# Scan stage: ssm projection computed transposed, silu folded into the bank reads, and side tasks in another order of slots

## What was changed

The ssm projection is computed as 64 x 256 (features on partitions), with `x_proj` as the stationary operand. Its mean squares come from a matrix product with a constant 64 x 64 matrix of group averages, its inverse roots from ScalarE (Square, Ln, Exp), and one VectorE instruction applies roots and weights; copy, square, sums and scale on VectorE, the power on GpSimd and the two transposes go. ScalarE applies Silu as it reads the banks of the convolution and of z, pair by pair, and loads the exp and ln table again after each. The two norm applications of x and the scale of the out-projection's norm move from VectorE to ScalarE, with a small VectorE instruction for the shift. The gated product is written over z in place of xc. `PLAN` and `BEHIND` are new.

```diff
--- before.py
+++ after.py
@@ -772,23 +772,24 @@
     PLAN = {
         0: [("out_part", 0), ("norm", 0)], 1: [("dt", 2), ("out_part", 1), ("y", -1), ("norm_apply", 0)],
         2: [("out_part", 2), ("turn", 0)], 3: [("out", 0), ("turn", 1)], 4: [("x_first", 0)],
-        5: [("dt", 3), ("x", 0), ("y", 0), ("out_apply", 0)], 6: [("out_part", 4), ("conv_first", 0)],
-        7: [("out_part", 5), ("conv", 0)], 8: [("x_first", 1)], 9: [("dt", 4), ("x", 1), ("y", 1)],
-        10: [("conv_first", 1)], 11: [("conv", 1)], 12: [("out_part", 6), ("x_first", 2)],
-        13: [("out", 1), ("dt", 5), ("x", 2), ("y", 2)], 14: [("conv_first", 2)],
-        15: [("conv", 2), ("x_first", 3)], 16: [("x", 3)], 17: [("dt", 6), ("conv_first", 3), ("y", 3)],
-        18: [("conv", 3)], 19: [("silu_x", 0), ("out_apply", 1)], 20: [("ssm_first", 0)],
-        21: [("dt", 7), ("ssm", 0), ("y", 4)], 22: [("z_first", 0)], 23: [("z", 0)], 24: [("ssm_apply", 0)],
-        25: [("turn_ssm", 0), ("y", 5)], 26: [("dt", 8), ("z_first", 1)], 27: [("z", 1)],
-        28: [("z_first", 2)], 29: [("dt", 9), ("z", 2), ("y", 6)], 30: [("z_first", 3), ("z", 3)],
-        31: [("silu_z", 0)],
+        5: [("dt", 3), ("x", 0), ("y", 0)], 6: [("conv_first", 0)], 7: [("conv", 0), ("out_scale", 0)],
+        8: [("x_first", 1), ("out_apply", 0)], 9: [("dt", 4), ("x", 1), ("y", 1)],
+        10: [("conv_first", 1)], 11: [("conv", 1)], 12: [("x_first", 2)],
+        13: [("dt", 5), ("x", 2), ("y", 2)], 14: [("conv_first", 2)], 15: [("conv", 2)],
+        16: [("x_first", 3)], 17: [("dt", 6), ("x", 3), ("y", 3)], 18: [("conv_first", 3)],
+        19: [("conv", 3)], 20: [("out_part", 4)],
+        21: [("ssm_first", 0), ("ssm", 0), ("dt", 7), ("y", 4)], 22: [("ssm_mean", 0), ("out_part", 5)],
+        23: [("out_part", 6)], 24: [("ssm_apply", 0), ("z_first", 0)],
+        25: [("z", 0), ("out", 1), ("y", 5)], 26: [("dt", 8), ("z_first", 1)], 27: [("z", 1)],
+        28: [("z_first", 2)], 29: [("dt", 9), ("z", 2), ("y", 6), ("out_scale", 1)],
+        30: [("z_first", 3), ("z", 3), ("out_apply", 1)], 31: [("out_store", 0)],
     }
     SLOTS = DC * G
 
 
     AHEAD = {"pool": 3, "act": 2, "dve": 0, "pe": 0, "sp": 0}
-    BEHIND = {"act": {"turn": 1, "z": 1, "conv": 1, "turn_ssm": 1, "dt": 1}, "dve": {"ssm": 1, "out": 1},
-              "pool": {"ssm": 1, "out": 2, "dt": 1}, "pe": {}, "sp": {}}
+    BEHIND = {"act": {"turn": 1, "x": 1, "z": 1, "conv": 1, "ssm": 1, "ssm_mean": 1, "dt": 1},
+              "dve": {"out": 2}, "pool": {"out": 3, "dt": 1}, "pe": {}, "sp": {}}
     assert DC == 8 and TC == 2 and N % G == 0
     TASKS = {engine: [[] for _ in range(SLOTS)] for engine in AHEAD}
...
     front = [task for slot in range(SLOTS) for task in PLAN.get(slot, [])
-             if task[0] in ("turn", "x", "conv", "z", "ssm", "turn_ssm")]
+             if task[0] in ("turn", "x", "conv", "z", "ssm", "ssm_mean")]
...
-        rms_inv = sb("rms_inv", [P, TC, 4])
+        rms = sb("rms", [RBC, L])
...
             batches("sp", sp, lambda t, j, g: None, {
-                "norm": norm, "turn_ssm": turn_ssm, "out": out})
+                "norm": norm, "ssm_apply": share_rows, "out": out, "out_store": out_store})
...
+            X.memset(rms_eps[:], RMS_EPS).then_inc(consts_ready, 1)
+            X.memset(group_mean[:], 0.0).then_inc(consts_ready, 1)
+            pool.wait_ge(consts_ready, 5)
+            X.memset(group_mean[0:R, 0:R], 1.0 / R).then_inc(consts_ready, 1)
+            X.memset(group_mean[R:RBC, R:RBC], 1.0 / N).then_inc(consts_ready, 1)
+            pool.wait_ge(consts_ready, 7)
+            X.affine_select(out=group_mean[R:RBC, R:R + N], in_=group_mean[R:RBC, R:R + N], compare_op=ALU.is_ge,
+                            fill=0.0, base=N - 1, pattern=[[0, N]], channel_multiplier=-1).then_inc(consts_ready, 1)
+            pool.wait_ge(consts_ready, 8)
+            X.affine_select(out=group_mean[R:RBC, R + N:RBC], in_=group_mean[R:RBC, R + N:RBC], compare_op=ALU.is_ge,
+                            fill=0.0, base=-N, pattern=[[0, N]], channel_multiplier=1).then_inc(consts_ready, 1)
...
 
                 b, parity = t
                 if j == 0:
-                    pool.wait_ge(z_ready, b + 1)
+                    pool.wait_ge(front_read, b * NF + NF)
                 pool.wait_ge(y_skip, b * DC + j + 1)
-                X.tensor_tensor(xc[:, parity, j, :], xc[:, parity, j, :], z[:, parity, j, :], ALU.mult)\
+                X.tensor_tensor(z[:, parity, j, :], xc[:, parity, j, :], z[:, parity, j, :], ALU.mult)\
                     .then_inc(y_ready, 1)
...
+            def norm_apply(t, n):
+
+                b, _ = t
+                act.wait_ge(shift_x, b + 1)
+                for k in range(TC):
+                    last = A.activation(x_in[:, k, :], x_in[:, k, :], ACT.Identity,
+                                        bias=shift[:, k:k + 1], scale=rstd[:, k:k + 1])
+                last.then_inc(xn_ready, 1)
+
+            def out_scale(t, k):
+                b, _ = t
+                normed = out_bank(b, k)[:, 0:H]
+                act.wait_ge(shift_out, b * TC + k + 1)
+                A.activation(normed, normed, ACT.Identity, bias=out_shift[:], scale=out_rstd[:])\
+                    .then_inc(out_normed, 1)
+
             def bank_full(b, task):
                 act.wait_ge(front_done, b * NF + FRONT[task] + 1)
 
@@ -1096,39 +1120,37 @@
                 b, parity = t
                 first_use(act, t)
                 bank_full(b, ("conv", i))
-                wait(act, y_used, (b - 2) * (DC // 2) + i + 1)
+                wait(act, y_ready, (b - 1) * DC)
                 bank = side_bank(b, ("conv", i))
                 for k in range(2):
                     j = 2 * i + k
-                    last = A.activation(xc[:, parity, j, :], bank[:, k * L:(k + 1) * L], ACT.Identity,
+                    last = A.activation(xc[:, parity, j, :], bank[:, k * L:(k + 1) * L], ACT.Silu,
                                         bias=conv_b[:, j:j + 1])
                 last.then_inc(front_read, 1)
+                A.preload_act_table_set(exp_and_ln)
 
             def z_part(t, i):
                 b, parity = t
                 bank_full(b, ("z", i))
+                wait(act, y_used, (b - 2) * (DC // 2) + i + 1)
                 bank = side_bank(b, ("z", i))
-                A.copy(z[:, parity, 2 * i:2 * i + 2, :], bank[:, 0:2 * L].rearrange("p (k l) -> p k l", k=2))\
-                    .then_inc(front_read, 1)
-
-            def silu_x(t, n):
-                b, parity = t
-                act.wait_ge(front_read, b * NF + FRONT["conv", DC // 2 - 1] + 1)
-                A.activation(xc[:, parity, :, :], xc[:, parity, :, :], ACT.Silu).then_inc(xc_ready, 1)
+                A.activation(z[:, parity, 2 * i:2 * i + 2, :], bank[:, 0:2 * L].rearrange("p (k l) -> p k l", k=2),
+                             ACT.Silu).then_inc(front_read, 1)
                 A.preload_act_table_set(exp_and_ln)
 
-            def silu_z(t, n):
-                b, parity = t
-                act.wait_ge(front_read, b * NF + NF)
-                A.activation(z[:, parity, :, :], z[:, parity, :, :], ACT.Silu).then_inc(z_ready, 1)
-                A.preload_act_table_set(exp_and_ln)
-
-            def turn_ssm(t, n):
-                b, parity = t
-                first_use(act, t)
-                bank_full(b, ("turn_ssm", 0))
-                A.activation(rbcT[:, parity, :], side_bank(b, ("turn_ssm", 0))[0:RBC, 0:L], ACT.Copy, scale=norm_w[:])\
-                    .then_inc(front_read, 1)
+            def ssm_square(t, n):
+                b, _ = t
+                bank_full(b, ("ssm", 0))
+                A.activation(rms[:], side_bank(b, ("ssm", 0))[0:RBC, 0:L], ACT.Square).then_inc(front_read, 1)
+
+            def ssm_root(t, n):
+
+                b, _ = t
+                bank_full(b, ("ssm_mean", 0))
+                A.activation(rms[:], side_bank(b, ("ssm", 0))[0:RBC, L:2 * L], ACT.Ln, bias=rms_eps[:])\
+                    .then_inc(ssm_rms, 1)
+                act.wait_ge(ssm_rms, b * 2 + 1)
+                A.activation(rms[:], rms[:], ACT.Exp, scale=-0.5).then_inc(ssm_rms, 1)
 
...
                 b, _ = t
                 dve.wait_ge(rstd_x, b + 1)
                 dve.sem_inc(pace, 1)
-                for k in range(TC):
-                    after(V.tensor_scalar(x_in[:, k, :], x_in[:, k, :], mean_var[:, k, 0:1], rstd[:, k:k + 1],
-                                          ALU.subtract, ALU.mult))
-                dve.sem_inc(xn_ready, 1)
+                after(V.scalar_tensor_tensor(shift[:], mean_var[:, :, 0], -1.0, rstd[:], ALU.mult, ALU.mult))
+                dve.sem_inc(shift_x, 1)
                 if isinstance(b, int) and b == 0:
-                    dve.wait_ge(consts_ready, 4)
...
-            def ssm_part(t, n):
-
-                b, _ = t
-                dve.wait_ge(front_done, b * NF + FRONT["ssm", 0] + 1)
```

(132 more changed lines are left out.)

3 lines of the change are left out of this document (1 added, 2 removed).

## The program it belongs to

```python
proj = hidden_states @ in_proj_w                    # 512 -> 2 x 1024
x, z = jnp.split(proj, 2, axis=-1)
...
xc = conv_b[None, :, None]                          # causal conv, 4 taps
for k in range(K):
    xc = xc + conv_w[None, :, k:k + 1] * xp[:, :, k:k + Lq]
xc = jax.nn.silu(xc)
ssm_p = jnp.einsum('bdl,ed->ble', xc, x_proj_w)     # 1024 -> 64
dt_r = rmsnorm(ssm_p[..., :R], dt_ln_w)             # R = 32
Bm = rmsnorm(ssm_p[..., R:R + N], B_ln_w)           # N = 16
Cm = rmsnorm(ssm_p[..., R + N:], C_ln_w)
dt = jax.nn.softplus(jnp.einsum('blr,dr->bdl', dt_r, dt_proj_w) + dt_bias[None, :, None])
A = -jnp.exp(A_log)
ys = _selective_scan(xc, dt, A, Bm, Cm)             # h = exp(dt A) h + dt B x;  y = C h, 16 states per channel
y = (ys + D_param[None, :, None] * xc) * jax.nn.silu(z)
return jnp.einsum('bdl,hd->blh', y, out_proj_w)
```

## The kernel as it stood

| | before |
|---|---|
| time, median of 3 | 1974.34 us |
| profiled execution, its time | 1968.41 us |
| profiled execution, span | 1966.6 us |
| PE busy | 1696.2 us (86%) |
| DVE busy | 1537.9 us (78%) |
| ACT busy | 898.9 us (46%) |
| POOL busy | 896.6 us (46%) |

### One profiled run, no edit

One profiled execution on the slowest core, in us unless ns is written; L12 is line 12 of the kernel. 1 busy time (PEld: TensorE's weight loads), 2 busy tenths in 40 slices (PEclk: granted clock), 3 DMA queues, 4 the chain that ended last, 5 costly groups with the idle time before them and its releaser, 6 DMA issues. The chain is left out here.

```text
span 1966.6 us, 22163 instructions
## 1 busy us (share of the span) xinstructions
PE 1696.2 (86%) x6418; PEld 1139.4 (58%) x6418; DVE 1537.9 (78%) x2341; ACT 898.9 (46%) x1914; POOL 896.6 (46%) x686
## 2 busy tenths in 40 slices
PE   8999999999944889898998898898898898765797
PEld 4454445444423667676676677677576677542653
DVE  5778877788853198988988888989889989895555
ACT  3243434334301366646646656656656556551311
POOL 1111111111110267666657657667667667772111
PEclk9999999999966899899999999999999999998889
DMA  8000100000002200300200300202103002001201
GB/s 294 18 27 17 33 17 17 32 16 22 11 11 74 96 2 1 108 1 12 108 1 11 110 0 22 98 0 74 47 1 104 15 11 97 0 22 47 85 27 59
DMA packets 40014, 86.05 MB, mean 44 GB/s; under 512 B 8336, under 2 KB 9616, under 8 KB 39888
## 3 DMA queue, kind: packets, MB, share of 16 engines
q1 hardware_dynamic: 39888, 84.60, 12.3%
HBM read 71.75 MB, written 12.85 MB: 43 GB/s over the span
## 5 line engine op out<-in xcount | busy, mean ns | idle before, releaser
L1009 POOL TENSOR_TENSOR c_state<-c_dtx,c_B_all 128x1024 f32<-128x1024 f32 x256 | 600.8, 2357 | 113.8 <-PE c_y L1276 109.2
L1170 DVE TENSOR_TENSOR_SCAN c_decay<-c_decay,c_state 128x1024 f32<-128x1024 f32 x256 | 586.5, 2291 | 82.3 <-ACT c_decay L1072 44.7
L1276 PE MATMUL c_y<-c_state,c_ident 128*128 128x256 f32 x2048 | 515.6, 397 | 126.5 <-DVE c_state L1172 126.5
L1072 ACT ACTIVATE c_decay<-c_dt,c_A_neg 128x256 f32<-128x256 f32 x1024 | 426.1, 464 | 261.7 <-DVE c_state L1172 257.4
L1276 PEld LDWEIGHTS c_y<-c_state,c_ident 128*128 128x128 f32 x2048 | 394.5, 197 | 219.2 <-DVE c_state L1172 152.0
L1172 DVE TENSOR_TENSOR c_state<-c_decay,c_C_all 128x1024 f32<-128x1024 f32 x256 | 313.4, 1224 | 8.8
L1305 PE MATMUL c_front<-c_xnT,c_in_proj 128*128 128x256 f32 x976 | 237.2, 388 | 16.1 <-ACT c_xc L1103 11.2
L1305 PEld LDWEIGHTS c_front<-c_xnT,c_in_proj 128*128 128x128 f32 x976 | 183.9, 193 | 60.7 <-issue 16.0
L681 PE MATMUL a_down_bank<-a_w_down,a_actT 128*128 128x512 f32 x352 | 163.4, 614 | 4.1 <-ACT a_actT L595 4.1
L639 PE MATMUL a_mm<-a_w_up,a_xnT 128*128 128x512 f32 (+1 forms) x384 | 155.1, 554 | 0.0
L639 PE MATMUL a_mm<-a_w_gate,a_xnT 128*128 128x512 f32 (+1 forms) x384 | 153.2, 556 | 2.0 <-ACT a_xnT L542 2.0
(11 more groups left out here) (243 smaller groups left out, 1882.3 us busy)
## 6 DMA issues: line engine op xcount, KB each, us to landing
c_B_all<-bc_rows SPq DMA_DIRECT2D x32, 512.0 KB, 7.8
c_C_all<-bc_rows SPq DMA_DIRECT2D x32, 512.0 KB, 8.6
a_x_in<-x SPq DMA_DIRECT2D x16, 256.0 KB, 2.8
c_in_proj<-in_proj SPq DMA_DIRECT2D x2, 2048.0 KB, 15.3
a_x_res<-x SPq DMA_DIRECT2D x16, 256.0 KB, 2.7
x_after_router<-a_x_out SPq DMA_DIRECT2D x16, 256.0 KB, 2.1
c_x_in<-x_after_router SPq DMA_DIRECT2D x8, 512.0 KB, 10.9
c_x_res<-x_after_router SPq DMA_DIRECT2D x8, 512.0 KB, 11.2
```

The source lines that it names most:

```text
L1009: X.tensor_tensor(state[:, g, :].rearrange("p (n l) -> p n l", n=GN), a, B_all[:, parity, g * GN:(g + 1) * GN, :], ALU.mult).then_inc(inpu ...
L1072: last = A.activation(decay[g % 2][:, n, :], dt[:, j % 2, :], ACT.Exp, scale=A_neg[:, j, g * GN + n:g * GN + n + 1])
L1170: V.tensor_tensor_scan(hidden, hidden, state[:, g, :], 0.0, ALU.mult, ALU.add).then_inc(scanned, 1)
L1276: last = T_.matmul(y_bank[j % 2][:, 0:L], ident[:], state[:, g, n * L:(n + 1) * L], start=(g == 0 and n == 0), stop=(g == G - 1 and n == G ...
```

## Timing with the edit

Change in run time: -3.4%.

| | before | after |
|---|---|---|
| time, median | 1974.44 us (1964.24 to 1978.55, 4 runs) | 1905.59 us (1904.27 to 1909.18, 4 runs) |
| profiled execution, span | 1966.6 us | 1902.5 us |
| first scan of VectorE starts | 680.4 us | 675.6 us |
| last scan of VectorE starts | 1785.9 us | 1723.3 us |

The kernel is 69 us faster; the ratio is 0.966, with a 95% interval of 0.963 to 0.969. Of the 64.1 us between the two spans, 57.8 us lie between the first scan and the last, 4.8 us before the first, and 1.5 us behind the last. So what counts is the length of a batch.

What follows compares the result with a forecast made beforehand. VectorE (123.7 us) and TensorE (126.0 us) were nearly even per 140 us batch, TensorE becoming the floor; 5 + 6 + 3.8 - 5, about 10 us, cut to 7.5, over 8 batches 60 us: 1915 us, range 1880 to 1955.

Steps and rivals of the forecast that it cites:

- 5 us of VectorE work less per batch: Scan stage, VectorE: norm applications, scalings and the ssm projection's chain leave, small instructions of about 1 us replace them; 5 us less.
- 6 us per batch of waiting for decays go: Scan's wait for decays, which ScalarE starts late behind its copy of x: about 6 us per batch saved, copy one slot later.
- 3.8 us per batch of waiting for the output statistics go: Output statistics' wait for the out-projection, 24.3 us in all, 3.8 us per batch: saved by going a slot later.
- 5 us per batch for the silus in pairs: ScalarE: six more silu blocks per batch, each with two 1.28 us table loads, make some scans wait; 5 us per batch lost.
- TensorE's 126 us become the floor: Scan stage: TensorE's work stays about 126 us per batch and cuts the gain from about 10 to about 7.5 us.

Runs made afterwards that it cites:

- blocks: Kernel after with plain copies, then one Silu over 2048 columns each for x and z: 1880.60 us; with small products as tensor_scalar too, 1880.28 us.

## Review

### Why the prediction was right in its sum and wrong in its terms

The forecast was 1915 us with a range of 1880 to 1955 us, and about 7.5 us less per batch (one sequence, 32 slots of the scan). The kernel took 1905.59 us where the kernel before took 1974.44 us, and over five batches a batch took 134.4 us in place of 141.6 us, 7.2 us less. Several terms behind that sum were wrong, in opposite directions, so that the sum came out close is in part luck.

**The main cause.** The gain comes from two parts of the change, each of which takes VectorE out of a wait or a chain that stood ahead of the scans. Each was measured alone in the kernel before. The turned ssm projection took 1942.5 us in place of 1974.6 us, 32 us less: one VectorE instruction of 0.47 us per batch in place of eight and a wait. The new order of side tasks took 1937.6 us in place of 1970.3 us, 33 us less: between 800 and 1700 us the scan's wait for decays falls from 39.2 to 7.1 us and the output statistics' wait from 24.3 to 4.6 us.

The four steps from the kernel before to the kernel after add up like this. The new order took 33 us off. The norm work on ScalarE on top of it took off another 2.5 us, which is within the noise. Turning the projection on top of both took 55 us (1935.1 to 1880.3 us), more than alone, since the old projection in the new order makes VectorE wait 5 us per batch for TensorE. Silus in pairs and two-tensor products, as the change has them, gave 25 us back (1880.3 to 1905.6 us), nearly all of it by the held instructions below. That the two parts measured alone sum to 65 us, near the whole 69 us, is therefore partly chance.

**"5 us of VectorE work less per batch" missed.** Busy time fell 1.5 us, from 125.0 to 123.5 us. This is the step that failed most. It priced the small instructions that come in place of the norm applications, the output's scaling and the projection's chain at about 1 us in all. Those that make the norms' shift are products of two tensors in SBUF, and when GpSimd is within an instruction of its own they last until it ends, up to 2.18 us for 0.15 us of work, 25.5 us over the stage. With the same products written with one tensor and a per-partition scalar the kernel took 1881.2 us, 24 us less. The Trainium skill, page "SBUF — State Buffer", section "Who interferes with whom", says that a VectorE instruction with two SBUF inputs contends with a GpSimd instruction that reads SBUF, and one with at most one SBUF input outside the 2-port modes does not; the trace agrees, 2.18 against 0.21 us.

The profile of the kernel before held the sign of it. The forecast took 1.3 us for one norm application of x, which is a mean: the 16 of them last 0.54 to 2.45 us.
```profile
L1190 DVE TENSOR_SCALAR c_x_in<-c_x_in,c_mean_var,c_rstd x16: 539/832/2448, 614.1 to 1535.8; 128x512 f32<-128x512 f32 x16
```
The first of the two here, VectorE then GpSimd, is the longest:
```profile
822.28 3.32 DVE L1190 TENSOR_SCALAR c_x_in<-c_x_in,c_mean_var,c_rstd 128x512 f32<-128x512 f32 x2 [0.64 <-POOL c_rstd L1015]
```
```profile
822.08 2.37 POOL L1009 TENSOR_TENSOR c_state<-c_dtx,c_B_all 128x1024 f32<-128x1024 f32 x1
```
It takes 2.45 us, beginning 0.2 us behind GpSimd's instruction and ending 0.3 us behind its end. So part of the "work" that left VectorE was time beside GpSimd, and what replaced it lay in the same place.

**"6 us per batch of waiting for decays go" held in the full change, but the wait is not worth its length.** It fell from 6.1 to 0.3 us per batch. But ScalarE's copy of x one slot later brought only 8 us when it was made alone, since the statistics' wait for TensorE then rose from 24.3 to 47.9 us. Put back in the kernel after, it cost 18 us: the wait for decays came back (29.9 us between 800 and 1700 us), and the wait for the inverse roots fell from 19.6 to 6.1 us. Both times another wait took part of the place.

**"3.8 us per batch of waiting for the output statistics go" held.** 24.3 us became 1.2 us. With both delays put back in the kernel after, it took 1931.5 us, 26 us more, where the two terms together, 9.8 us in each of eight batches, would have said 78 us. The fall of the wait for the inverse roots to 6.1 us explains a part of that; the rest stays open.

**"5 us per batch for the silus in pairs" missed.** With the small products unheld, pairs took 1881.2 us and blocks 1880.3 us, though pairs need 12 table loads of 1.28 us more per batch. The stretches of 3.2 us (load, silu, load) fall mostly into time in which ScalarE would wait for VectorE's next product: between 800 and 1700 us that wait is 171 us with pairs and 214 us with blocks. In the change as made, blocks took 1880.6 us, 25 us less than pairs, but that is the held products, which the blocks shift out of GpSimd's way.

**"TensorE's 126 us become the floor" was not what stopped it.** TensorE was busy 126.1 us of the 134.4 us per batch, as forecast, but with the small products unheld a batch took 130.4 us (TensorE busy 125.0 us). So 4 of the 134.4 us per batch were the price of the held products, and no floor. Whether TensorE limits a batch at 130 us no run shows.

**Not forecast:** the 3.3 us per batch in which VectorE waits for ScalarE's inverse roots (19.6 us in 6 times), about 1.6 us per batch in which its small products wait for GpSimd's inverse roots (10.7 us in 6.8 batches), and the 5 us by which the first scan starts earlier. Turning the projection brought the first scan forward in the new order (684.5 to 677.2 us) and not in the old one (680.4 to 680.1 us); why stays open.

So the sum met the measured time because the misses nearly cancel: 3.5 us too much for VectorE's work and about 5 us of waits left out on one side, 5 us too much for the silus and 2.5 us for a floor that did not bind on the other. How the 3.3 us wait would trade against a later `ssm_apply` was not tried.

### What to carry to other kernels

When a task moves off a busy engine, price what stays behind: a product of two one-element tensors can cost more than the 512 columns it replaced when another engine holds it (1.1 against 0.8 us on average here), and written with a per-partition scalar operand it took 0.21 us each time. Find out whether a wait is worth its length by removing it alone and by putting it back in the finished kernel; here the same slot was worth 8 us one way and 18 us the other. An experiment that shifts phases can gain for another reason than the one it was made for, so look at every instruction's mean, not only those that were edited.

### What the runs showed of the hardware

A VectorE product of two small tensors in SBUF was held until GpSimd's running instruction ended: 0.15 us alone, 2.18 us held. It also met the old chain's 128x128 product, 0.28 us alone in the kernel before and 2.28 us when held. The scan and the product with C, which read PSUM for one operand, kept 2.29 and 1.22 us throughout, and the one-element product with a scalar operand took 0.21 us inside GpSimd's instruction.

One tensor alone is not what keeps an instruction free. The addition that goes ahead of x's inverse root has one tensor of two elements per partition and takes 0.17 us alone; here it lasted 2.10 us and ended 0.03 us behind GpSimd's. VectorE, then GpSimd, kernel after:
```profile
1345.16 2.10 DVE L1204 TENSOR_SCALAR c_var_eps<-c_mean_var 128x2 f32<-128x2 f32 x1
```
```profile
1344.88 2.35 POOL L1023 TENSOR_TENSOR c_state<-c_dtx,c_B_all 128x1024 f32<-128x1024 f32 x1 [5.12 <-PE c_y L1287]
```
The run with the scalar operand also wrote x's product of two elements as two of one element, so no run shows what a scalar operand alone does for two.

A switch of ScalarE's table and back cost the two loads and nothing beside. The timeline of ScalarE, kernel after:
```profile
910.99 1.28 ACT L1137 ACT_TABLE_LOAD   x1 [0.18 <-PE c_front L1316]
912.28 0.60 ACT L1137 ACTIVATE c_z<-c_front 128x512 f32<-128x512 f32 x1
912.89 1.28 ACT L1139 ACT_TABLE_LOAD   x1
914.19 1.67 ACT L1080 ACTIVATE c_decay<-c_dt,c_A_neg 128x256 f32<-128x256 f32 x4
```
Each next instruction starts within 0.02 us of the end of the one before. The Trainium skill, page "ScalarE: Activation LUTs", section "What ACT_TABLE_LOAD costs", gives 1283 ns for the load, as measured here, and a drain of 1380 ns with it, which this trace does not show; here the measurement decides.
